# The queue that issues the transfer of the negated row maxima, in a fused graph-attention layer

### What does this kernel compute?

```python
q, k, v = heads(x @ Wq), heads(x @ Wk), heads(x @ Wv)
scores = einsum('bhnd,bhmd->bhnm', q, k) / sqrt(32)
attn = softmax(where(adj, scores, -inf), axis=-1)
out = einsum('bhnm,bhmd->bhnd', attn, v).transpose(0, 2, 1, 3).reshape(b, n, d)
x = layernorm(x + relu(out) @ Wo)
```

### What does the change do?

The transfer is issued from ScalarE instead of from SyncE, one position later than ScalarE's copy of the maxima, so behind one more exponential and, where there is one, one more seed of a mask. SyncE no longer waits for the copy. Bytes and addresses are the same.

```diff
-SYNC_JOBS = [("x", 1, 2), ("max", 1, 0), ("pack", 1, 1), ("adj", 1, 2), ("pack", 0, 2), ("max", 0, 1), ("x", 0, 3),
-             ("store", 0, -1), ("residual", 0, 0), ("adj", 0, 3)]
+SYNC_JOBS = [("x", 1, 2), ("pack", 1, 1), ("adj", 1, 2), ("pack", 0, 2), ("x", 0, 3), ("store", 0, -1),
+             ("residual", 0, 0), ("adj", 0, 3)]
...
-SCALAR_EXTRA = [(1, "max_t", 1, 0), (2, "x_t", 0, 2), (4, "mask_t", 0, 1), (4, "mask_t", 1, 1), (9, "x_t", 1, 2),
+SCALAR_EXTRA = [(1, "max_t", 1, 0), (2, "lay", 1, 0), (2, "x_t", 0, 2), (4, "mask_t", 0, 1), (4, "mask_t", 1, 1),
...
-                (17, "max_t", 0, 1), (19, "rows", 0, -1), (20, "v", 0, 1), (20, "rows", 1, -1), (23, "rows", 2, -1),
+                (16, "mask_t", 3, 1), (17, "max_t", 0, 1), (18, "lay", 0, 1), (19, "rows", 0, -1), (20, "v", 0, 1),
...
-            def lay_out_max(b, g):
-
-                wait_apart(sp, max_copied, b.count(2, g + 1), sp_passed)
-                pack = q_pack[b.parity]
-                sp.dma_start(pack[ROWS:ROWS + 1, g * HG + 1:(g + 1) * HG, :].bitcast(F32),
-                             pack[ROWS + 1:ROWS + HG, g * HG, :].bitcast(F32)).then_inc(max_laid[b.parity][g], 16)
...
+            def lay_out_max(b, g, _):
+                pack = q_pack[b.parity]
+                act.wait_ge(max_copied, b.count(2, g + 1))
+                act.dma_start(pack[ROWS:ROWS + 1, g * HG + 1:(g + 1) * HG, :].bitcast(F32),
+                              pack[ROWS + 1:ROWS + HG, g * HG, :].bitcast(F32)).then_inc(max_laid[b.parity][g], 16)
```

More of the change, by code:

```diff
@@ L142 @@
 SHORT = [(job, part, rel) for _, job, part, piece, rel in EXTRA if job != "pv" and piece == 0]
-SCALAR_EXTRA = [(1, "max_t", 1, 0), (2, "x_t", 0, 2), (4, "mask_t", 0, 1), (4, "mask_t", 1, 1), (9, "x_t", 1, 2),
-                (11, "evac", 0, 0), (12, "qk", 0, 2), (14, "qk", 1, 2), (16, "mask_t", 2, 1), (16, "mask_t", 3, 1),
-                (17, "max_t", 0, 1), (19, "rows", 0, -1), (20, "v", 0, 1), (20, "rows", 1, -1), (23, "rows", 2, -1),
-                (24, "v", 1, 1), (28, "rows", 3, -1), (28, "qk", 2, 2), (30, "evac", 1, 0), (31, "qk", 3, 2)]
+SCALAR_EXTRA = [(1, "max_t", 1, 0), (2, "lay", 1, 0), (2, "x_t", 0, 2), (4, "mask_t", 0, 1), (4, "mask_t", 1, 1),
+                (9, "x_t", 1, 2), (11, "evac", 0, 0), (12, "qk", 0, 2), (14, "qk", 1, 2), (16, "mask_t", 2, 1),
+                (16, "mask_t", 3, 1), (17, "max_t", 0, 1), (18, "lay", 0, 1), (19, "rows", 0, -1), (20, "v", 0, 1),
+                (20, "rows", 1, -1), (23, "rows", 2, -1), (24, "v", 1, 1), (28, "rows", 3, -1), (28, "qk", 2, 2),
+                (30, "evac", 1, 0), (31, "qk", 3, 2)]
 GPSIMD_EXTRA = [(10, "rstd", 0, -1), (15, "attn", 0, 0), (30, "attn", 1, 0)]
@@ L371, in store @@
                 sp.dma_start(out_v[b.index], y[:, :, :]).then_inc(out_stored, 16)
-            jobs = {"x": load_x, "adj": load_adj, "pack": lay_out, "max": lay_out_max, "residual": load_residual,
+            jobs = {"x": load_x, "adj": load_adj, "pack": lay_out, "residual": load_residual,
                     "store": store}
@@ L623, in _ @@
             jobs = {"x_t": copy_x_hi, "qk": copy_hi, "v": copy_v, "max_t": copy_max, "mask_t": copy_mask_t,
-                    "evac": copy_pv, "rows": normalise_rows}
+                    "evac": copy_pv, "rows": normalise_rows, "lay": lay_out_max}
             def period(b):
@@ L638, in period @@
                             half = part // 2 if job == "mask_t" else part
-                            bank = None if job in ("evac", "rows") else bank_of(job, half, b.plus(rel))
+                            bank = None if job in ("evac", "rows", "lay") else bank_of(job, half, b.plus(rel))
                             jobs[job](b.plus(rel), part, bank)
```

### What does the profiler show before the change?

How to read it: one execution, slowest core, us unless ns; L and a number is a source line. 1 busy time by engine, 2 the same in 40 slices (tenths; PEclk the granted TensorE clock), 3 DMA queues, 4 the chain that set the end, 5 groups by cost and what they waited for, 6 DMA issues and landing times.

```text
span 834.2 us, 15044 instructions
## 1 busy us (share of the span) xinstructions
PE 744.1 (89%) x3963; PEld 436.7 (52%) x4024; DVE 568.9 (68%) x1477; ACT 632.0 (76%) x1220; POOL 534.1 (64%) x430
## 2 busy tenths in 40 slices
PE   6659999899998999989997999989899999999883
PEld 5335556465554655545554556555455655555422
DVE  3557678587866868576885868667685868787412
ACT  3128888788887888768887887868888878888860
POOL 3005658587683859668584867847595785859641
PEclk8669999999999999999999999989999999999976
DMA  7994939496874949578593958669394967842101
GB/s 185 123 134 83 145 86 138 96 146 95 142 113 117 136 103 145 81 132 122 128 137 93 145 84 159 88 137 131 110 137 69 173 78 153 114 94 33 52 24 52
DMA packets 63290, 94.15 MB, mean 113 GB/s; under 512 B 4769, under 2 KB 30369, under 8 KB 63233
## 3 DMA queue, kind: packets, MB, share of 16 engines
q1 hardware_dynamic: 62144, 92.49, 65.6%
q10 hardware_dynamic: 1088, 1.05, 0.4%
HBM read 34.60 MB, written 8.39 MB: 52 GB/s over the span
## 4 chain that ended last, share of the span: by engine, by line
PE 59%; DMA 17%; ACT 8%; issue 7%; DVE 7%; SPq 0%; POOL 0%; ACTq 0%; DVEq 0%; POOLq 0%
DMA q_pack<-q_pack 15%; PE ps_st L428 12%; PE ps_pv L444 12%; PE ps_s L411 11%; PE ps_short L478 8%; PE ps_short L519 7%; PE ps_short L457 4%; ACT probs_t L570 3%; DVE ps_s L665 3%; ACT ps_st L580 2%; PE ps_short L467 2%; DMA k_pack<-lo_k 1%; PE ps_st L432 1%; PE ps_short L499 1%; ACT q_pack L603 1%
## 5 line engine op out<-in xcount | busy, mean ns | idle before, releaser
L665 DVE CUSTOM_DVE_ANT_0 ps_s<-ps_s,mask 128x512 f32<-128x512 f32 x512 | 351.7, 700 | 186.0 <-PE ps_s L411 165.7
L570 ACT ACTIVATE probs_t<-ps_st 128x512 f32<-128x512 f32 x512 | 306.3, 607 | 127.3 <-PE ps_st L428 122.2
L774 POOL TENSOR_TENSOR probs_sum<-probs_sum,probs_t 128x512 f32<-128x512 f32 x248 | 315.7, 1304 | 5.8 <-ACT probs_t L570 1.2
L428 PE MATMUL ps_st<-q_pack,k_pack 97*128 97x512 f32 x512 | 232.9, 457 | 39.5 <-DMA q_pack<-q_pack 30.8
L411 PE MATMUL ps_s<-k_pack,q_pack 96*128 96x512 f32 x512 | 236.3, 463 | 11.3 <-DVE row_max L665 6.7
L580 ACT CAST ps_st<-mask_t 128x512 f32<-128x512 bf16 x384 | 231.5, 603 | 2.0
L774 POOL TENSOR_TENSOR probs_sum<-probs_t 128x512 f32<-128x512 f32 x124 | 154.6, 1278 | 65.7 <-ACT probs_t L570 65.7
L428 PEld LDWEIGHTS ps_st<-q_pack,k_pack 97*128 97x128 f32 x512 | 98.5, 193 | 140.1 <-issue 63.6
L785 POOL TENSOR_TENSOR attn_t<-attn_t,inv_t 128x512 f32<-128x512 f32 x32 | 40.9, 1278 | 186.5 <-DVE inv_t L706 177.8
L444 PE MATMUL ps_pv<-probs_t,v_sb 128*32 128x512 f32 x1024 | 137.3, 633 | 0.0
L411 PEld LDWEIGHTS ps_s<-k_pack,q_pack 96*128 96x128 f32 x512 | 101.9, 199 | 36.0 <-DVE row_max L665 20.8
(11 more groups left out here) (100 smaller groups left out, 808.5 us busy)
## 6 DMA issues: line engine op xcount, KB each, us to landing
adj_in<-in_adj SPq DMA_DIRECT2D x32, 512.0 KB, 7.2
q_pack<-hi_q SPq DMA_DIRECT2D x64, 256.0 KB, 6.1
k_pack<-hi_k SPq DMA_DIRECT2D x64, 256.0 KB, 8.7
q_pack<-lo_q SPq DMA_DIRECT2D x32, 256.0 KB, 5.8
k_pack<-lo_k SPq DMA_DIRECT2D x32, 256.0 KB, 11.0
y<-in_x SPq DMA_DIRECT2D x16, 512.0 KB, 3.7
out<-y SPq DMA_DIRECT2D x16, 512.0 KB, 3.0
x_in<-in_x SPq DMA_DIRECT2D x30, 256.0 KB, 3.6
```

The source lines that it names most:

```text
L428: mm = pe.matmul(bank[:, :], k_pack[b.parity][0:ROWS + 1, g * HG + i, t * P:(t + 1) * P], q_pack[b.parity][0:ROWS + 1, g * HG + i, :], sta ...
L570: act.activation(probs_t[:, slot_of(g, t), i, :], ps_st[n % ST_BANKS][:, :], ACT.Exp, scale=SCALE).then_inc(probs_ready, 1)
L665: dve.tensor_tensor_reduce(ps_s[n % 2][:, :], ps_s[n % 2][:, :], mask[b.parity][:, t, :], 1.0, -3.0e38, ALU.add, ALU.max, row_max[b.parity ...
L774: ins = pool.tensor_tensor(probs_sum[g][:, i, :], so_far[:, i, :], probs_t[:, slot_of(g, t), i, :], ALU.add)
```

### How fast was the old version?

| what | before |
|---|---|
| median of 3 runs | 837.85 us (832.65 to 843.09) |
| the profiled execution | 836.02 us, span 834.2 us |
| TensorE (PE) busy | 744.1 us, 89% |
| ScalarE (ACT) busy | 632.0 us, 76% |
| VectorE (DVE) busy | 568.9 us, 68% |
| GpSimd (POOL) busy | 534.1 us, 64% |
| q1, SyncE's queue | 92.49 MB, 65.6% of the 16 engines' span |
| q10, ScalarE's queue | 1.05 MB, 0.4% |
| chain that ended last | PE 59%, DMA 17%, ACT 8%, issue 7%, DVE 7% |
| of that chain, the transfer q_pack<-q_pack | 15% |

### What happened to the run time?

Run time went up by 2.7%.

The changed kernel takes 860.34 us (859.54 to 861.06, 4 runs) against 837.44 us of the kernel before. The ratio is 1.027, with a 95% interval of 1.021 to 1.034: slower by 2.7%. The profiled execution took 859.54 us, with a span of 857.8 us.

The account below looks back on a forecast made before the run. TensorE, with the 6 KB maxima move it waits for, was taken as the bound. Removing 40 of 46.2 us of waits gains 28 us, less 9 us for ScalarE's issues: 837.85 - 19 = 819 us, range 802 to 838 us.

Parts of the forecast that it names:

- a place where TensorE waits behind the large transfers: First transposed tile of the first head group, each batch: TensorE waits for the 6 KB maxima move, about 2.9 us a batch.
- On ScalarE's queue, which is empty then, nothing stands ahead of it: Maxima move on ScalarE's queue: issued near 432.8 us, it lands within 4.9 us in most batches, sparing TensorE its wait.
- The sum: Whole kernel: 28 us gained less 9 us for issues is 19 us less, so 837.85 - 19 = 819 us.
- its 46.2 us: TensorE's idle time at all waits for the maxima move, taken as 30.8 + 15.4 us; 40 us of it was to go.
- a gain of 28 us: End-to-end worth of 40 us of removed TensorE waits, taken between 21 us by ScalarE's ratio and 40 if TensorE sets the pace.
- The 9 us taken for ScalarE's issues: ScalarE: 32 issues of 0.76 us are 24 us of its time, of which 9 us count on the path.
- the 1.7 us a batch that the later issue was feared to cost: Slower case: the move lands 1.7 us later than now in 16 batches, 27 us.
- The way to the other side: Shared DMA engines: the move still comes behind pack packets, giving 874 us; slower by over 2% has chance 0.10.
- Its price of 36 us: Slower case's cost: 27 us for later landings in 16 batches and 9 us for ScalarE's issues, giving 874 us.

### Why was the prediction wrong?

- That the change acts on a place where TensorE waits behind the large transfers was right. The wait is there in nearly every batch. With the first group's pack (six transfers of 256 KB) issued behind the small move (the 6 KB transfer of the maxima) instead of ahead of it, all on SyncE's queue, the kernel took 797.5 us instead of 837.4 us, so the gain was to be had.
- The step that failed is "On ScalarE's queue, which is empty then, nothing stands ahead of it". The queue was empty, the DMA engines were not. Issued at 439.64 us on its own queue, the move's packets started at 447.39 us, behind nearly all packets of what SyncE had issued before it, and it landed 8.6 us after its issue, against 8.5 us on SyncE's queue. The packets took 0.1 us each. The Trainium skill (DMA: Bandwidth & Descriptors, "Issuing engines are not separate DMA queues") says that transfers started by different engines run on the same 16 DMA engines; the trace agrees. The same page, under "Queues, rings and completion order", has an engine take turns between its queues packet by packet, by which the move would have landed early if its packets had stood in the engines' queues from the time of its issue. It did not land early. Whether they stood there the trace does not show.
- The prediction did not see what SyncE would do once it no longer waited for ScalarE's copy of the maxima. That is the main cause of the measured loss: the 256 KB input load, held behind the move until then, now goes ahead of it and adds about 0.7 us to most waits of a first group (2.02 to 2.75 us in the batch looked at). TensorE's idle time at these places rose from 31.5 to 43.7 us. With everything still on SyncE and only this load moved ahead of the small move, the kernel took 853.6 us, 1.8% more than before. With the load held back until the move had landed, and ScalarE still issuing, it took 836.3 us, ratio 0.998 (0.995 to 1.002): the loss was gone.
- A second, small place of the same kind is at the end of the run: the last batch's pack, no longer held, goes ahead of the second group's move of the batch before, and TensorE waits 3.56 us. With that pack alone held back this wait was gone and the kernel took 856.5 us instead of 860.3 us, a difference that the intervals of the two ratios do not separate from noise.
- Most of the loss is not idle time but clock. Of the 23.6 us by which the span grew, 8.6 us are more idle time and 15.0 us are longer busy time of TensorE for the same matmuls, with 123.6 us at the lower granted clock against 88.6 us before. In the batch looked at, the 0.73 us of longer wait were followed by matmuls that took 4.72 us at a clock of 0.50 instead of 2.60 us at 1.00. The sum had no term for the clock. That the clock followed from the longer waits is read from the traces, where most of the added spells begin at the ends of these waits; no run changed the clock alone.
- The waits were counted too high and priced too low. The prediction added 30.8 us of the matmul and 15.4 us of the weight load, but these are the same waits seen by two parts of one engine, so its 46.2 us were really 31.5 us. For 40 us of waits removed it counted a gain of 28 us, between 40 and the 21 us that follow if only ScalarE's share of a wait counts (1.05 of 2.02 us). With the pack issued behind the move the waits were all but gone (0.6 us), and the gain was 40 us: 29.4 us less idle time of TensorE and 9.5 us of busy time that came back with the clock. Most of the waiting time did reach the end, and the clock came on top.
- The 9 us taken for ScalarE's issues, and the 1.7 us a batch that the later issue was feared to cost, did not show. With the load held back the ratio is 0.998 with all 32 issues in place, and with the issue moved up to 0.03 us after the copy the kernel still took 864.7 us. As long as no other transfer is issued in between, a later issue behind a backlog lands no later. What the issues would cost in a kernel without these waits stays open: in the run that was to show it, with the move on ScalarE's queue and SyncE's pack held until it had landed (814.1 us), the packs also started later and were waited for.
- The way to the other side that the prediction named, the move coming behind the pack packets in the shared DMA engines, is what happened. Its price of 36 us is not: 27 us for landings that are late by the whole delay of the issue, and 9 us for the issues. With the load held back neither showed (ratio 0.998). The measured loss has another reason, the load that went ahead, so it does not bear out that price.

### What carries over to other kernels?

A small transfer that an engine waits for was not hurried here by another queue while the same DMA engines worked off a backlog; what counted was what had been issued before it, on either queue. Issue the urgent transfer first and the bulk behind it: here that order, on one queue, was worth 40 us, and the change of queue was worth nothing. When a wait is taken out of an issuing engine's program, look at what that wait had been holding back, for it will now go ahead; and price a wait of TensorE with the clock that it may cost behind it, not with its length alone.

### What was not expected of the hardware?

With its own queue empty, a transfer of three 2 KB packets waited 7.75 us for the other queue's backlog before its first packet started, and 1.93 us was its whole latency with nothing ahead of it. The traces fit an order of issue over both queues, with one batch less clear: in the second one 206 packets of the loads of `in_x` that had been issued before the small transfer started behind it. Where the 256 KB load was issued 1.18 us ahead of the small transfer, 240 of its 256 packets started ahead of the small transfer's; where it was issued 0.31 us behind it, 252 started behind them. What makes this order no run shows. And 0.7 us more of idle time decided about the clock: after waits of 1.4 to 2.1 us in the middle of the kernel before, the lower clock followed in 3 of 11 cases, after waits of 1.9 to 2.8 us in the changed kernel in 8 of 11. The length of the wait alone does not decide it: in the changed kernel it followed a wait of 1.85 us and not one of 2.26 us.
